# The opening of a fused state-space and ternary feed-forward kernel: moments split four and two

**Profile.** One profiled execution on the slowest core, in us unless ns is written; L12 is line 12 of the kernel. 1 busy time (PEld: TensorE's weight loads), 2 busy tenths in 40 slices (PEclk: granted clock), 3 DMA queues, 4 the chain that ended last, 5 costly groups with the idle time before them and its releaser, 6 DMA issues.

```text
span 556.4 us, 9404 instructions; the slowest of 8 cores (551.8 to 556.4 us)
## 1 busy us (share of the span) xinstructions
PE 531.3 (95%) x3213; PEld 269.1 (48%) x3228; DVE 390.1 (70%) x579; ACT 292.6 (53%) x357; POOL 110.7 (20%) x115
## 2 busy tenths in 40 slices
PE   4788999999999998999999999999999999999997
PEld 0366776777444443444444444444444444444443
DVE  5788888875699955558887698897647373553733
ACT  3668899998634798977877777322110202010100
POOL 6000000000100086777881000001100101010100
PEclk9799999999999999999999999999999999999999
DMA  7999999959869998911312965139664637353511
GB/s 199 193 251 311 317 300 297 302 166 307 286 228 312 326 335 291 320 35 59 143 75 77 302 222 170 63 90 212 187 191 77 180 90 184 124 103 126 102 77 75
DMA packets 21918, 107.17 MB, mean 193 GB/s; under 512 B 3014, under 2 KB 3014, under 8 KB 14576
## 3 DMA queue, kind: packets, MB, share of 16 engines
q1 hardware_dynamic: 15844, 86.79, 48.6%
q0 software_dynamic: 5728, 19.69, 15.5%
q10 hardware_dynamic: 300, 0.09, 0.1%
HBM read 92.19 MB, written 16.78 MB: 196 GB/s over the span
## 4 chain that ended last, share of the span: by engine, by line
PE 77%; DVE 6%; DMA 5%; ACT 5%; DVEq 4%; issue 4%; SPq 0%; ACTq 0%
PE pX L1482 10%; PE pY L1482 9%; PE pW L1482 7%; PE pW L1319 7%; PE pQ L1482 6%; PE pY L1295 6%; PE pX L1433 5%; PE pY L1433 5%; PE pQ L1419 4%; PE pW L1433 3%; PE pQ L1433 3%; PE pY L1419 3%; PE pW L1419 3%; DMA kr<-w 3%; PE pX L1419 2%
## 5 line engine op out<-in xcount | busy, mean ns | idle before, releaser
L631 POOL DMA_DIRECT2D xr<-scr_yw x16 | 13.7, 854 | 210.9 <-ACT xr L851 210.5
L1319 PE MATMUL pW<-woT,yT 128*128 128x512 bf16 x225 | 51.0, 379 | 1.6 <-ACT yws L723 0.6
L961 DVE TENSOR_TENSOR u<-xn,gm 128x1024 bf16<-128x1024 f16 x80 | 49.5, 685 | 0.3 <-issue 0.2
L851 ACT ACTIVATE xr<-xr,sb,sa 128x1024 f32<-128x1024 f32 x16 | 19.8, 1241 | 42.3 <-DMA xr<-x 42.3
L1295 PE MATMUL pY<-PP,u 128*128 128x128 bf16 x640 | 39.7, 223 | 0.9 <-ACT yT L716 0.9
L1295 PEld LDWEIGHTS pY<-PP,u 128*128 128x128 bf16 x640 | 37.4, 100 | 1.2 <-issue 0.9
L1319 PEld LDWEIGHTS pW<-woT,yT 128*128 128x128 bf16 x240 | 22.7, 98 | 25.5 <-issue 0.5
L588 POOL DMA_DIRECT2D scr_yw<-yws x16 | 9.5, 594 | 126.8 <-ACT yws L723 126.8
L845 ACT ACTIVATE fold<-pW 128x512 f32<-128x512 f32 x4 | 2.4, 597 | 53.8 <-PE pW L1482 53.8
L845 ACT ACTIVATE fold<-pQ 128x512 f32<-128x512 f32 x4 | 2.4, 597 | 52.6 <-PE pQ L1482 52.6
L1419 PE MATMUL pQ<-xT,w1q 128*128 128x512 f16 x128 | 28.9, 379 | 0.6 <-DVE w1q L1043 0.6
(11 more groups left out here) (219 smaller groups left out, 1117.9 us busy)
## 6 DMA issues: line engine op xcount, KB each, us to landing
p<-w SPq DMA_DIRECT2D x16, 1024.0 KB, 6.5
g<-w SPq DMA_DIRECT2D x15, 1024.0 KB, 10.3
kr<-w SPq DMA_DIRECT2D x14, 1024.0 KB, 13.7
gx<-x SPq DMA_DIRECT2D x16, 512.0 KB, 7.9
scr_yw<-yws POOLq DMA_DIRECT2D x16, 512.0 KB, 9.0
xr<-x SPq DMA_DIRECT2D x16, 512.0 KB, 3.9
xr<-scr_yw POOLq DMA_DIRECT2D x16, 512.0 KB, 6.0
out<-xr SPq DMA_DIRECT2D x15, 512.0 KB, 2.9
```

Source lines behind the costliest of these rows:

```text
L631: gp.dma_start(xr[i][:, :], scr_yw.ap()[e * 128:(e + 1) * 128, :], accum_op=ALU.add).then_inc(d_acc[i], 16)
L851: ac.activation(xr[i][:, :], xr[i][:, :], AF.Identity, bias=sb[:, e:e + 1], scale=sa[:, e:e + 1]).then_inc(s_xs, 1)
L961: dv.tensor_tensor(u[c % 2][k][:, :], xn[c % 4][:, :], gm[k][:, :], ALU.mult)
L1319: inst = te.matmul(pO[i][:, hf * 512:(hf + 1) * 512], yT[i % 2][:, b * 128:(b + 1) * 128], woT[:, q:q + 512], start=(b == 0), stop=(b == 7))
```

**Old kernel.**

| what | value |
| --- | --- |
| time, median of 3 runs | 557.84 us (556.76 to 614.01) |
| the profiled execution, its own time | 557.91 us |
| its span on the slowest core (core 2) | 556.4 us (all cores: 551.8 to 556.4) |
| PE busy | 531.3 us, 95% of the span |
| DVE busy | 390.1 us, 70% |
| ACT busy | 292.6 us, 53% |
| POOL busy | 110.7 us, 20% |

**Computes.**

```python
# per batch entry: x is 2048 x 1024; xn = _layernorm(x); out = x + attn(xn) + ffn(xn)
residual = x
xn = (x - mu) / jnp.sqrt(var + LN_EPS) * ln_gamma + ln_beta
dt = jnp.exp(log_dt)
dA = jnp.exp(-jnp.exp(log_A) * dt[:, None])      # (1024, 64)
dB = B_param * dt[:, None]
def step(h, u):
    h = dA * h + dB * u[..., None]
    return (h, jnp.einsum('dn,bdn->bd', C_param, h) + D_param * u)
...
y = jnp.einsum('btd,ed->bte', y, W_out) + b_out
return residual + y
...
h = jnp.einsum('bsd,fd->bsf', x, _ternary(W1)) + b1
h = jax.nn.gelu(h, approximate=False)
return jnp.einsum('bsf,df->bsd', h, _ternary(W2)) + b2
```

**Change tried.** The powers four and five are computed on GpSimd and not on VectorE. The moments are gathered in two groups: rows 0 to 7 (moments 0 to 3) in the old bank and rows 8 to 11 (moments 4 and 5) in a bank of pY, each with its own eviction by ScalarE into `mrow`, whose gap rows GpSimd clears. VectorE makes `mrg` after both `stats` and ahead of `aggregate`. The four broadcasts go to four PSUM tiles (pY, pW, pX, pQ), and VectorE evicts the one in pX. On TensorE the moments four and five, `transpose_x(0)`, `moment_columns` and `transpose_x(1)` follow the broadcasts; `ssm_local(0)` is cut in halves around `transpose_V(0)`; `ssm_local(1)` stands ahead of `transpose_V(1)` and `chunk_Q(1)`. On VectorE `make_u(0)` stands ahead of the scaling of the moment columns. The load of `sel8` is the first on GpSimd.

```diff
@@ -39,7 +39,9 @@
 NMR = 2 * NKX
-CW = (NKX + 1) * NMR
+KM = 32 + 2 * (NKX - NU)
+CM = 2 * NU * NU + 2 * (NKX - NU) ** 2
+CW = CM + NMR
 RWID = 3 * 512 + 3 * 128
@@ -64,6 +66,14 @@
+def _moment_cols(k):
+    if k < NU:
+        return slice(2 * NU * k, 2 * NU * (k + 1))
+    n = 2 * (NKX - NU)
+    lo = 2 * NU * NU + n * (k - NU)
+    return slice(lo, lo + n)
+
+
 def _host_constants():
@@ -95,8 +105,9 @@
         for k in range(NKX):
-            cC[64 * hf:64 * hf + 64, k * NMR + 2 * k + hf] = 1.0
-    cC[0:NMR, NKX * NMR:] = np.eye(NMR)
+            lo, row = _moment_cols(k).start, 2 * (k % NU) + hf
+            cC[64 * hf:64 * hf + 64, lo + row] = 1.0
+            cC[row + (32 if k >= NU else 0), CM + 2 * k + hf] = 1.0
     cS = np.zeros((2 * NU, 2 * NU * 128))
@@ -372,6 +383,9 @@
         s_mom = sem("s_mom")
+        s_gmd = sem("s_gmd")
+        s_wp = sem("s_wp")
+        s_mz = sem("s_mz")
         s_var = sem("s_var")
@@ -566,18 +580,26 @@
             def _(gp):
+                gp.dma_start(sel8[0:2 * NU, :], cS_in.ap()).then_inc(d_sel, 16)
+                gp.memset(mrow[0:32, :], 0.0).then_inc(s_mz, 1)
                 gp.memset(wv[0][:, :], 0.0)
...
                 gp.dma_start(cID16[:, :], cID_in.ap()).then_inc(d_cid, 16)
-                gp.dma_start(sel8[0:2 * NU, :], cS_in.ap()).then_inc(d_sel, 16)
                 gp.dma_start(cQ[:, :], cQ_in.ap()).then_inc(d_tab, 16)
...
                 gp.dma_start(wv[1][RW:RW + NV, :], cWE_in.ap()).then_inc(d_we, 16)
+                for k in range(NU, NKX):
+                    if k == NU:
+                        gp.wait_ge(s_w, NU)
+                    else:
+                        gp.wait_ge(s_wp, k - NU)
+                    gp.tensor_tensor(wk[k][:, :], wk[k - 1][:, :], lG[:, :],
+                                     ALU.mult).then_inc(s_wp, 1)
                 gp.wait_ge(d_x[1], 16)
@@ -652,7 +674,7 @@
                     ac.wait_ge(s_bc, i + 1)
-                    ps = pW if i % 2 == 0 else pY
+                    ps = {0: pW, 1: pY, 2: pW, 4: pQ}[i]
                     ac.activation(gm[k][:, :], ps[:, :], AF.Copy, bias=0.0,
@@ -724,20 +746,24 @@
                 gm_evict(0)
+                ac.wait_ge(s_mrow, 1)
                 ac.wait_ge(s_mrg, 1)
-                ac.activation(mrow[0:NMR, :], pQ[0:NMR, 512:1024], AF.Copy, bias=0.0,
+                ac.wait_ge(s_mz, 1)
+                ac.activation(mrow[0:2 * NU, :], pQ[0:2 * NU, 512:1024], AF.Copy, bias=0.0,
                               scale=1.0).then_inc(s_mev, 1)
+                sqrt1(0)
                 gm_evict(1)
-                sqrt1(0)
+                normalise(0)
                 gm_evict(2)
-                normalise(0)
-                gm_evict(3)
                 gm_evict(4)
...
                 normalise(1)
+                ac.wait_ge(s_mrow, 2)
+                ac.activation(mrow[32:KM, :], pY[0:KM - 32, 0:512], AF.Copy, bias=0.0,
+                              scale=1.0).then_inc(s_mev, 1)
                 xT_evict(0)
+                xT_evict(1)
                 VT_evict(0)
-                xT_evict(1)
                 yT_evict(0)
@@ -934,17 +960,17 @@
                 stats(0)
-                dv.drain()
-                power(4)
                 stats(1)
-                dv.drain()
-                power(5)
-                aggregate(0)
                 dv.wait_ge(s_mrow, 1)
...
                                  ALU.mult).then_inc(s_mrg, 1)
+                dv.drain()
+                aggregate(0)
                 finish_pair(0)
+                dv.wait_ge(s_bc, 4)
+                dv.tensor_copy(gm[2][:, :], pX[:, :]).then_inc(s_gmd, 1)
+                dv.drain()
@@ -956,8 +982,8 @@
                     for k in K_ORDER:
-                        if c == 0:
-                            dv.wait_ge(s_gm, BC_ORDER.index(k) + 1)
+                        if c == 0 and k != 2:
+                            dv.wait_ge(s_gm, {NU: 1, 0: 2, 1: 3, 3: 4}[k])
                         dv.tensor_tensor(u[c % 2][k][:, :], xn[c % 4][:, :], gm[k][:, :], ALU.mult)
@@ -979,7 +1005,8 @@
-                mom = pQ[:, 0:8 * NKX].rearrange("p (k b) -> p k b", b=8)
+                make_u(0)
+                mom = pW[:, 0:8 * NKX].rearrange("p (k b) -> p k b", b=8)
                 dv.wait_ge(s_mom, 1)
@@ -997,7 +1024,6 @@
                 inst.then_inc(s_vm, 1)
-                make_u(0)
                 make_u(1)
@@ -1289,12 +1315,15 @@
                     for hb in range(2):
-                        for k in K_ORDER:
-                            for b in range(4 * hb, 4 * hb + 4):
-                                bs = slice(b * 128, (b + 1) * 128)
-                                te.matmul(pY[:, bs], u[c % 2][k][:, bs],
-                                          PP[c % 2][:, k * 128:(k + 1) * 128],
-                                          start=(k == 0 and b == 4 * hb), stop=False)
+                        ssm_local_half(c, hb)
+
+                def ssm_local_half(c, hb):
+                    for k in K_ORDER:
+                        for b in range(4 * hb, 4 * hb + 4):
+                            bs = slice(b * 128, (b + 1) * 128)
+                            te.matmul(pY[:, bs], u[c % 2][k][:, bs],
+                                      PP[c % 2][:, k * 128:(k + 1) * 128],
+                                      start=(k == 0 and b == 4 * hb), stop=False)
@@ -1333,22 +1362,27 @@
                 def moment(k):
-                    te.wait_ge(s_w, k + 1)
-                    inst = te.matmul(pQ[0:NMR, 512:1024], cC[:, k * NMR:(k + 1) * NMR],
-                                     wk[k][:, :], start=(k == 0), stop=(k == NKX - 1))
-                    if k == NKX - 1:
+                    if k < NU:
+                        te.wait_ge(s_w, k + 1)
+                    else:
+                        te.wait_ge(s_wp, k - NU + 1)
+                    dst = (pQ[0:2 * NU, 512:1024] if k < NU else pY[0:KM - 32, 0:512])
+                    inst = te.matmul(dst, cC[:, _moment_cols(k)], wk[k][:, :],
+                                     start=(k in (0, NU)), stop=(k in (NU - 1, NKX - 1)))
+                    if k in (NU - 1, NKX - 1):
                         inst.then_inc(s_mrow, 1)
...
                 def moment_columns():
-                    te.wait_ge(s_mev, 1)
-                    mom = pQ[:, 0:8 * NKX].rearrange("p (k h j) -> p j k h", h=2, j=4)
+                    te.wait_ge(s_mev, 2)
+                    te.wait_ge(s_gm, 3)
+                    mom = pW[:, 0:8 * NKX].rearrange("p (k h j) -> p j k h", h=2, j=4)
                     for j in range(4):
-                        inst = te.matmul(mom[:, j, :, :], mrow[0:NMR, j * 128:(j + 1) * 128],
-                                         cC[0:NMR, NKX * NMR:CW], start=True, stop=True)
+                        inst = te.matmul(mom[:, j, :, :], mrow[0:KM, j * 128:(j + 1) * 128],
+                                         cC[0:KM, CM:CW], start=True, stop=True)
                     inst.then_inc(s_mom, 1)
...
                 te.wait_ge(d_cC, 16)
-                for k in range(NKX):
+                for k in range(NU):
                     moment(k)
@@ -1356,23 +1390,27 @@
                 bc_pair(pW, 1)
+                bc_pair(pX, 2)
+                te.wait_ge(s_mev, 1)
+                bc_pair(pQ, 3)
+                te.wait_ge(s_gm, 2)
+                for k in range(NU, NKX):
+                    moment(k)
+                te.wait_ge(d_cid, 32)
+                te.wait_ge(s_gmd, 1)
+                transpose_x(0)
                 moment_columns()
-                te.wait_ge(s_gm, 2)
-                bc_pair(pY, 2)
-                te.wait_ge(s_gm, 3)
-                bc_pair(pW, 3)
-                te.wait_ge(d_cid, 32)
-                transpose_x(0)
+                transpose_x(1)
+                te.wait_ge(s_gm, 4)
+                chunk_Q(0)
+                te.wait_ge(d_we, 32)
+                ssm_local_half(0, 0)
                 transpose_V(0)
-                transpose_x(1)
-                chunk_Q(0)
-                te.wait_ge(s_gm, NU + 1)
-                te.wait_ge(d_we, 32)
-                ssm_local(0)
+                ssm_local_half(0, 1)
                 ssm_state(0)
+                ssm_local(1)
                 transpose_V(1)
                 chunk_Q(1)
-                ssm_local(1)
                 ssm_state(1)
```

**Predicted.** The opening was taken as one chain of dependent steps through VectorE, TensorE and ScalarE; of 2.5 us gained by chunk 0, the new order leaves about 0.1, up to 0.5 more: 557.5 us, range 555.3 to 559.4.

**Outcome.** New time over old: 1.005, so close to no change.

| kernel | median, us | ratio to the kernel before, 95% interval |
| --- | --- | --- |
| before | 558.13 (8 runs) | 1 |
| with the change | 559.91 (8 runs) | 1.005 (1.0036 to 1.0063) |

A forecast was written before the change was run, and what follows sets the result against it.

The forecast's parts named there:

- The head of the chain gets shorter: Opening, VectorE: without two powers of 0.69 us and a wait of 1.15 us, `mrg` begins some 2.8 us earlier.
- Chunk 0 ends 2.5 us earlier: End of chunk 0's state product: the first `yT` begins at about 29.1 us instead of 31.64.
- The new order gives the gain back: ScalarE, chunk 1: `VTs` waits behind `ssm_local(1)`, so `sd` comes 4.7 us after `yT`, at 33.8 us; about 0.1 us left.
- The rival, that `ssm_local(1)` runs at half clock: TensorE, ahead of `VTs`: low clock makes it 3.83 instead of 2.39 us, 1.4 us later, 559.3 us; no separate chance given.
- Behind it the chunks run as before: Everything after `sd` of the second pair: the chunks run unchanged, with no further gain or loss.

**Why the prediction was wrong.**

Forecast were 557.5 us, from 555.3 to 559.4, as good as no change. Measured were 559.91 us and a ratio of 1.005 (1.0036 to 1.0063). Two causes make the loss, and both were shown by runs. First, TensorE's order: with `ssm_local(1)` moved ahead of `transpose_V(1)` and `chunk_Q(1)` in the kernel before, and nothing else, the time rose by a ratio of 1.0047 (1.0022 to 1.0072). Second, GpSimd's program: three instructions of no use added to it in the kernel before cost 1.0032 (1.0018 to 1.0046). With the old order and three further GpSimd instructions in the changed kernel the ratio was 0.9993 (0.9981 to 1.0004); with the old order alone it was 1.0028 (1.0012 to 1.0045). By these ratios the two cost some 2.6 and 1.8 us, more than the whole loss of 2.8 us. The traces account for the difference: under the new order the second stage (the first feed-forward product) began at a mean of 150.94 us in the kernel before and of 149.38 us with the whole change, so the changed opening, which ends chunk 0 earlier, is worth 1.6 us there. The intervals are wide, and this sum is an estimate from these runs.

Two steps of the prediction failed: the size of the gain at the head of the opening, and the tail that was taken for fixed.

- **The head of the chain gets shorter: right in kind, and mis-sized.** `mrg`, the scaled moments that start the chain of broadcasts, was put 2.8 us earlier; this counted VectorE's wait of 1.15 us for the last moment as gone. On the mean of the eight cores `mrg` began at 15.78 instead of 17.20 us, 1.4 us earlier. The powers had left VectorE's path, but VectorE still waited, 0.61 to 1.84 us and 1.09 us on the mean, now for TensorE's sums of the first four moments. The 2.74 us between the slowest core of before and that of after (17.73 and 14.99 us) meet the forecast by the luck of which cores these were.
- **Chunk 0 ends 2.5 us earlier: too much, by what the head lacked.** `yT`, ScalarE's eviction that ends chunk 0, began at a mean of 30.17 instead of 31.47 us, 1.3 us earlier, and 1.0 us earlier between the slowest cores. The half clock is not the reason: the local product of chunk 0 ran at a granted clock of 0.50 for part of its time before as well, and took 4.16 us before and 3.83 us with the change on the mean of the cores; only on the slowest core was it longer, 4.85 us against 3.83 us on the slowest of before. It could have been shorter: with matmuls of no use ahead of it it took 2.6 us.
- **The new order gives the gain back: right, and its sum held.** From `yT` to `sd`, the step of ScalarE that releases chunks 2 and 3, were forecast 4.7 us; they took 4.4 us on every core, against a mean of 1.9 us before. ScalarE waited 2.86 us of it for the transpose that now stands behind `ssm_local(1)`. So 2.5 us were given back, as forecast; with 1.3 us of gain instead of 2.5 this is a loss: `sd` began at a mean of 34.55 us, where it had been 33.35 us (on the slowest cores 35.01 and 33.89 us, with a forecast of 33.8).
- **The rival, that `ssm_local(1)` runs at half clock: did not happen.** It took 2.39 us on every core. The clock fell behind it: TensorE idled 1.8 to 1.9 us for the late `xn`, then the granted clock between 37.5 and 40 us was 0.50 to 0.90 by core, and the first projection took 4.0 to 5.3 us on the eight cores instead of 3.4 to 3.6 us. On the slowest core it was 1.00 from 34 to 36 us and 0.50 from 37.5 to 40 us. The Trainium skill has this in "TensorE: Matmul & The Clock Gate", Part 1: the array's clock is held at half unless work releases it. This trace agrees with it, by the two granted clocks just given. But it was not the main cause: with the clock held up by filler, the second stage began 0.64 us earlier and two runs took 560.0 and 560.2 us.
- **"Behind it the chunks run as before": the other step that failed.** It took the tail for fixed. The quad stage, 200 us later, grew by 1.1 us (98.66 to 99.79 us, mean of the cores). A gap of 0.24 to 0.27 us on GpSimd between 266 and 274 us shows on all eight cores of each of the five kernels with three more GpSimd instructions than before, and on none of the three with none or six more. In the five, 7 or 8 of the 8 cores have behind 280 us a weight quantisation that VectorE needs 0.7 to 0.95 us longer for, and in the three none. So a difference of 0.12 to 0.15 us in the starts of two engines decides which of them waits, and only VectorE's wait reaches TensorE: the load of the next weights is issued when the quantisation is done. TensorE's waits for `u3t`, which VectorE makes behind that load, were at the end of the stage 1.60 to 1.76 us on the mean of the cores in the five, and 0.73 to 1.06 us in the three. The Trainium skill says in "SBUF — State Buffer", section "Who interferes with whom", that a VectorE instruction with two inputs in SBUF and a GpSimd instruction that reads SBUF exclude each other, and "Issue order, not op shape, decides who blocks." This trace agrees: VectorE 0.12 us ahead, GpSimd takes 1.58 us; level, VectorE takes 1.66 us.

Open stays what the GpSimd gap is. It depends on the number of GpSimd instructions ahead of it. With none more, GpSimd has another gap, of 0.48 us at 197 to 202 us, on all eight cores; with three more that one is absent and the one of 0.24 to 0.27 us shows; with six more neither does. This fits the loading of code, but does not show it: packets of an instruction queue move at about this time in kernels with and without the gap (on core 2 at 271.5 to 271.9 us with the change, 2 us behind its gap, and at 272.9 to 274.2 us before). The Trainium skill calls such a crossing of blocks "mostly hidden" ("Runtime: NRT & Kernel Launch", section "Instruction fetch mechanics"); if that is what the gap is, 0.24 us of it was not hidden here.

Open, too, is how far the stage's load waits add to it. The quad stage varies by core from 97.4 to 102.3 us in the profiled executions, with waits for weight loads in it, and the ratio, not one profile, carries the verdict there.

Why the faster opening is worth nothing once both causes are gone: `sd` then waits for VectorE's aggregates (the mean and variance of the layer norm), and these ended at a mean of 33.11 us against 33.26 us before. With the order put back, ScalarE stood idle 1.49 us for them (core 7), because VectorE itself had waited 1.66 us for the late moment columns between its two first chunks. `sd` began at a mean of 33.21 us with both causes undone, against 33.35 us before.

**What to carry to other kernels.**

When work is moved ahead in one engine's fixed order, look for the small instruction that used to run in the shadow of another engine and ask what queue it now holds up: here 0.39 us of transposes held ScalarE for 2.9 us. And when an instruction is added to an engine's program, compare the later stages too, core by core: a shift of 0.1 to 0.3 us between two engines that collide can cost more there than the change was worth where it was made. Dummies of the same instruction count in the old kernel test that at the price of one run. And judge a step on the mean of the cores: between the two slowest cores `mrg` seemed to gain 2.7 us, on the mean it gained 1.4 us.

**What the runs showed of the hardware.**

- A gap of 0.24 us on GpSimd came with three instructions some 260 us earlier and went with six, at the same place in its program on all eight cores; a gap of 0.48 us some 70 us ahead of it was there only without them.
- VectorE and GpSimd stretch each other: 0.75 to 1.66 us and 1.09 to 1.58 us for the same instructions, by starts 0.12 us apart. VectorE's quantisation of 0.75 us took 0.17, 0.45 and 0.91 us longer where GpSimd's sum, begun ahead of it or level with it, had 0.37, 0.65 and 1.10 us left: the rest of that sum less some 0.2 us.
- Ten matmuls of no use in idle stretches of 0.65 and 1.83 us kept the granted clock at 1.00 on all eight cores between 36 and 44 us (first projection 3.62 us), and brought back 0.64 us of the start of the next stage and nothing that two runs could show in the time.
